# Linear attention of one layer: products of keys and values per token, cumulative sums by a triangle of ones, weighting and sums over features on VectorE

### Which function is being tuned?

```python
# x: layer norm of the residual, 16 sequences, T = 256 tokens, D = 128, h = 16 heads of 8
q = _heads(x @ Wq.T, h)
k = _heads(x @ Wk.T, h)
v = _heads(x @ Wv.T, h)
g = _heads(jax.nn.sigmoid(x @ Wg.T + bg), h)
qf = jax.nn.softplus(q) * (g + 1e-06)
kf = jax.nn.softplus(k)
kv = kf[..., :, None] * v[..., None, :]
kv_cum = jnp.cumsum(kv, axis=2)          # over tokens
z_cum = jnp.cumsum(kf, axis=2)
num = jnp.einsum('bhtd,bhtde->bhte', qf, kv_cum)
den = jnp.einsum('bhtd,bhtd->bht', qf, z_cum) + 1e-06
out = num / den[..., None]
out = out.transpose(0, 2, 1, 3).reshape(B, T, h * dh)
out = out @ Wo.T                          # added to the residual
```

### What does the change do?

The stage is written anew, with tokens on partitions throughout and all 16 sequences in one unrolled pipeline. Projections of a half's 128 tokens are one matmul of 512 columns (k, q, gate, v) and one of 128 for the gate's bias. VectorE forms, per token, the 8 x 128 products of keys and values (`kv`), beside them keys and queries. TensorE sums them over tokens by a triangle of ones, and for the second half adds the whole first half by a matrix of ones. VectorE multiplies the sums by the queries (`prod`), sums over the 8 features of a head in one reduction, and divides; the result is transposed back by TensorE, copied by ScalarE and projected. The sigmoid is now Exp(-Ln(1 + Exp(-g))) on ScalarE. GpSimd keeps only the layer norm's reciprocal root. The masks that the old form needed are no longer built. Below are the added lines; the removed ones are those of the class `Linear` shown above.

```diff
+        self.kv = sb("lkv", [P, 2, TT, LD + 2, D])
+        self.prod = sb("lprod", [P, TT, LD + 1, D])
+        self.red = sb("lred", [P, TT, LD + 1, LH])
+        self.inv = sb("linv", [P, TT, LH])
+        self.mag = sb("lmag", [P, 2, TT, 3, D])
+        self.o = sb("lo_tokens", [P, 2, TT, D])
...
+        proj, sums, even, turned = banks[0:2], banks[2:6], banks[6], banks[7]
+        den, y = even[:, 0:TT * D], even[:, TT * D:2 * TT * D]
+        HALF_V = LD // 2
...
+            def pe_project(pe, i):
+                pe.wait_ge(f.done, i + 1)
+                wait(pe, s["s_kv"], i)
+                wait(pe, s["s_eg"], i)
+                for t in range(TT):
+                    pe.matmul(proj[t][:, :], f.xnT[:, i % 2, t * P:(t + 1) * P],
+                              self.wT[:, 0:4, :].rearrange("p n d -> p (n d)"), start=True, stop=False)
+                    last = pe.matmul(proj[t][:, 2 * D:3 * D], self.ones[0:1, :], self.bg[0:1, :],
+                                     start=False, stop=True)
+                last.then_inc(s["s_proj"], 1)
+            def pe_sums(pe, i):
+                pe.wait_ge(s["s_kv"], i + 1)
+                kv = self.kv[:, i % 2, :, :, :]
+                for t in range(TT):
                     for n in range(2):
+                        wait(pe, s["s_prod"], 5 * (i - 1) + 2 * t + n + 1 if i else 0)
+                        bank = sums[2 * t + n][:, :]
+                        cols = slice(n * HALF_V, (n + 1) * HALF_V)
+                        if t:
+                            pe.matmul(bank, self.ones[:, :], kv[:, 0, cols, :].rearrange("p v d -> p (v d)"),
+                                      start=True, stop=False)
+                        pe.matmul(bank, self.tri[:, :], kv[:, t, cols, :].rearrange("p v d -> p (v d)"),
+                                  start=(t == 0), stop=True).then_inc(s["s_cum"], 1)
+                wait(pe, s["s_prod"], 5 * i)
+                wait(pe, s["s_x"], i - 1)
+                for t in range(TT):
+                    if t:
+                        pe.matmul(den[:, t * D:(t + 1) * D], self.ones[:, :], kv[:, 0, LD, :], start=True, stop=False)
+                    last = pe.matmul(den[:, t * D:(t + 1) * D], self.tri[:, :], kv[:, t, LD, :],
+                                     start=(t == 0), stop=True)
+                last.then_inc(s["s_cum"], 1)
+            def pe_back(pe, i):
+                pe.wait_ge(s["s_o"], i + 1)
+                pe.wait_ge(f.done, min(i + 4, B))
+                wait(pe, s["s_oT"], i)
+                for t in range(TT):
+                    last = pe.transpose(turned[:, T + t * P:T + (t + 1) * P], self.o[:, i % 2, t, :], f.ident[:, :])
+                last.then_inc(s["s_back"], 1)
+            def pe_out(pe, i):
+                pe.wait_ge(s["s_oT"], i + 1)
+                wait(pe, s["s_x"], i)
+                wait(pe, s["s_prod"], 5 * (i + 1))
+                for t in range(TT):
+                    last = pe.matmul(y[:, t * D:(t + 1) * D], self.oT[:, i % 2, t * P:(t + 1) * P], self.wT[:, 4, :],
+                                     start=True, stop=True)
+                last.then_inc(s["s_y"], 1)
+            @block.tensor
+            def _(pe):
+                for i in range(-3, B):
+                    if 0 <= i + 1 < B:
+                        pe_sums(pe, i + 1)
+                    if i + 3 < B:
+                        pe_turn(pe, i + 3)
+                    if 0 <= i:
+                        pe_back(pe, i)
+                        pe_out(pe, i)
+                    if i + 3 < B:
+                        pe_project(pe, i + 3)
...
+            def act_features(act, i):
+                mag = self.mag[:, i % 2, :, :, :]
+                act.wait_ge(s["s_proj"], i + 1)
+                wait(act, s["s_qf"], i - 1)
+                for t in range(TT):
+                    last = act.activation(mag[:, t, 0:2, :].rearrange("p c d -> p (c d)"), proj[t][:, 0:2 * D],
+                                          ACT.Abs)
+                last.then_inc(s["s_mag"], 1)
+                for t in range(TT):
+                    last = act.activation(mag[:, t, 2, :], proj[t][:, 2 * D:3 * D], ACT.Exp, scale=-1.0)
+                last.then_inc(s["s_eg"], 1)
+                act.wait_ge(s["s_mag"], 2 * i + 1)
+                act.activation(mag[:, :, 0:2, :].rearrange("p t c d -> p t (c d)"),
+                               mag[:, :, 0:2, :].rearrange("p t c d -> p t (c d)"), ACT.Exp, scale=-1.0) \
+                   .then_inc(s["s_mag"], 1)
+                act.wait_ge(s["s_mag"], 2 * i + 2)
+                act.wait_ge(s["s_eg"], i + 1)
+                flat = mag.rearrange("p t c d -> p (t c d)")
+                act.activation(flat, flat, ACT.Ln, bias=1.0).then_inc(s["s_ln"], 1)
+                act.wait_ge(s["s_ln"], i + 1)
+                act.activation(mag[:, :, 2, :], mag[:, :, 2, :], ACT.Exp, scale=-1.0).then_inc(s["s_sig"], 1)
+            @block.scalar
+            def _(act):
+                for i in range(-3, B):
+                    if i + 3 < B:
+                        act_xnT(act, i + 3)
+                    if 0 <= i:
+                        act_back(act, i)
+                    if i + 3 < B:
+                        act_features(act, i + 3)
...
+            def dve_weigh(dve, i):
+                queries = self.kv[:, i % 2, :, LD + 1, :]
+                dve.wait_ge(s["s_qf"], i + 1)
+                wait(dve, s["s_red"], i)
+                for t in range(TT):
+                    for n in range(2):
+                        dve.wait_ge(s["s_cum"], 5 * i + 2 * t + n + 1)
+                        dve.tensor_tensor(self.prod[:, t, n * HALF_V:(n + 1) * HALF_V, :],
+                                          sums[2 * t + n][:, :].rearrange("p (v d) -> p v d", d=D),
+                                          queries[:, t:t + 1, :].broadcast_to([P, HALF_V, D]), ALU.mult) \
+                           .then_inc(s["s_prod"], 1)
+                dve.wait_ge(s["s_cum"], 5 * (i + 1))
+                wait(dve, s["s_y"], i)
+                dve.tensor_tensor(self.prod[:, :, LD, :], den.rearrange("p (t d) -> p t d", d=D), queries, ALU.mult) \
+                   .then_inc(s["s_prod"], 1)
+            def dve_reduce(dve, i):
+                dve.wait_ge(s["s_prod"], 5 * (i + 1))
+                dve.tensor_reduce(self.red[:, :, :, :].rearrange("p t v h -> p (t v h)"),
+                                  self.prod[:, :, :, :].rearrange("p t v (h e) -> p (t v h) e", e=LD),
+                                  mybir.AxisListType.X, ALU.add).then_inc(s["s_red"], 1)
+                dve.wait_ge(s["s_red"], i + 1)
+                dve.tensor_scalar(self.inv[:, :, :], self.red[:, :, LD, :], LEPS, None, ALU.add) \
+                   .then_inc(s["s_eps"], 1)
+                dve.wait_ge(s["s_eps"], i + 1)
+                dve.reciprocal(self.inv[:, :, :], self.inv[:, :, :]).then_inc(s["s_inv"], 1)
+                dve.wait_ge(s["s_inv"], i + 1)
+                wait(dve, s["s_back"], i - 1)
+                for t in range(TT):
+                    last = dve.tensor_tensor(self.o[:, i % 2, t, :].rearrange("p (h v) -> p h v", v=LD),
+                                             self.red[:, t, 0:LD, :].rearrange("p v h -> p h v"),
+                                             self.inv[:, t, :, None].broadcast_to([P, LH, LD]), ALU.mult)
+                last.then_inc(s["s_o"], 1)
+            def dve_features(dve, i):
+                dve.wait_ge(s["s_ln"], i + 1)
+                wait(dve, s["s_cum"], 5 * (i - 1))
+                for t in range(TT):
+                    last = dve.scalar_tensor_tensor(
+                        out=self.kv[:, i % 2, t, LD:, :].rearrange("p c d -> p (c d)"), in0=proj[t][:, 0:2 * D],
+                        scalar=0.0, in1=self.mag[:, i % 2, t, 0:2, :].rearrange("p c d -> p (c d)"),
+                        op0=ALU.max, op1=ALU.add)
+                last.then_inc(s["s_soft"], 1)
+                dve.wait_ge(s["s_soft"], i + 1)
+                for t in range(TT):
+                    last = dve.tensor_tensor(
+                        self.kv[:, i % 2, t, 0:LD, :].rearrange("p v (h e) -> p v h e", e=LD),
+                        proj[t][:, 3 * D:4 * D].rearrange("p (h v) -> p v h", v=LD)[:, :, :, None]
+                        .broadcast_to([P, LD, LH, LD]),
+                        self.kv[:, i % 2, t, LD:LD + 1, :].rearrange("p o (h e) -> p o h e", e=LD)
+                        .broadcast_to([P, LD, LH, LD]), ALU.mult)
+                last.then_inc(s["s_kv"], 1)
+                dve.wait_ge(s["s_sig"], i + 1)
+                queries = self.kv[:, i % 2, :, LD + 1, :]
+                dve.scalar_tensor_tensor(out=queries, in0=self.mag[:, i % 2, :, 2, :], scalar=LEPS, in1=queries,
+                                         op0=ALU.add, op1=ALU.mult).then_inc(s["s_qf"], 1)
+            def dve_add(dve, i):
+                dve.wait_ge(s["s_y"], i + 1)
+                here = f.x[:, slot(i), :]
```

(194 more changed lines are left out.)

3 lines of the change are left out of this document (removed).

### Where does the old version spend its time?

How to read it: one execution, slowest core, us unless ns; L and a number is a source line. 1 busy time by engine, 2 the same in 40 slices (tenths; PEclk the granted TensorE clock), 3 DMA queues, 4 the chain that set the end, 5 groups by cost and what they waited for, 6 DMA issues and landing times. The chain is left out here.

```text
span 4617.9 us, 90251 instructions
## 1 busy us (share of the span) xinstructions
PE 3832.6 (83%) x22026; PEld 2720.1 (59%) x22026; DVE 3846.5 (83%) x22176; ACT 2192.0 (47%) x7588; POOL 2581.5 (56%) x4937
## 2 busy tenths in 40 slices
PE   5888888888888888888888888888888679889688
PEld 3555565555655555556555555655565458656477
DVE  4999999999999999999999999999999332556522
ACT  2555555555555555555555555555555233322133
POOL 2767766776776666767766676667667320111210
PEclk8888778878887778878888787777878589777599
DMA  2111111111111111111111111111111100000000
GB/s 81 31 27 27 26 26 26 27 30 30 26 31 24 28 26 26 26 26 26 32 26 28 26 26 26 26 26 26 26 26 28 40 1 1 1 1 1 1 1 19
DMA packets 176316, 110.29 MB, mean 24 GB/s; under 512 B 74418, under 2 KB 172852, under 8 KB 175796
## 3 DMA queue, kind: packets, MB, share of 16 engines
q1 hardware_dynamic: 175796, 104.51, 11.5%
HBM read 16.39 MB, written 2.10 MB: 4 GB/s over the span
## 5 line engine op out<-in xcount | busy, mean ns | idle before, releaser
L739 DVE MATCH_REPLACE8 left<-top,left 128x112 f32<-128x112 f32 (+17 forms) x5408 | 1409.0, 266 | 0.0
L753 DVE MAX8 top<-left 128x8 f32<-128x112 f32 (+18 forms) x5600 | 1368.4, 283 | 3.4
L669 ACT COPY pT<-bank 128x128 f32<-128x128 f32 (+11 forms) x1536 | 346.7, 265 | 947.7 <-PE bank L597 939.7
L597 PE MATMUL bank<-spost,e 128*128 128x128 f32 (+15 forms) x2816 | 593.7, 348 | 126.0 <-POOL spost L859 125.9
L590 PE MATMUL bank<-gathered,pre 128*128 128x40 f32 (+31 forms) x2048 | 535.4, 386 | 81.5 <-DMA gathered<-dots 51.5
L857 POOL TENSOR_TENSOR rtotal<-total,minus_one 128x2 f32<-128x2 f32 x512 | 384.7, 751 | 384.4 <-ACT e_early L660 189.5
L597 PEld LDWEIGHTS bank<-spost,e 128*128 128x128 f32 (+15 forms) x2816 | 396.8, 197 | 322.3 <-POOL spost L859 165.0
L842 POOL TENSOR_SCALAR below<-mixed,top 128x136 f32<-128x136 f32 (+8 forms) x576 | 566.2, 995 | 0.0
L590 PEld LDWEIGHTS bank<-gathered,pre 128*128 128x128 f32 x2048 | 376.1, 225 | 190.6 <-issue 94.3
L859 POOL TENSOR_SCALAR spost<-post,rtotal 128x128 f32<-128x128 f32 x1024 | 392.6, 394 | 124.1 <-PE bank L597 77.8
L739 DVE MATCH_VALUE_LOAD left<-top,left 128x8 f32 x5408 | 401.0, 74 | 5.0
(11 more groups left out here) (208 smaller groups left out, 7305.9 us busy)
## 6 DMA issues: line engine op xcount, KB each, us to landing
gathered<-dots SPq DMA_DIRECT2D x32, 144.0 KB
gathered<-dots SPq DMA_DIRECT2D x32, 140.0 KB
gathered<-dots SPq DMA_DIRECT2D x32, 136.0 KB
gathered<-dots SPq DMA_DIRECT2D x32, 132.0 KB
v<-in_mem_v SPq DMA_DIRECT2D x32, 128.0 KB, 2.3
gathered<-dots SPq DMA_DIRECT2D x32, 128.0 KB
ew<-in_ew SPq DMA_DIRECT2D x16, 256.0 KB, 5.5
gathered<-dots SPq DMA_DIRECT2D x32, 124.0 KB
```

The costliest lines, as they stand in the source:

```text
L597: last = nc.tensor.matmul(post_bank[n % 2][base(k):base(k) + m, k * P:(k + 1) * P], powers(n)[:, j:j + m], spost[:, n % 2, :], start=True, ...
L669: last = act.copy(pT[half][k][rows, :, at:at + ROWS], post_bank[n % 2][rows, k * P:(k + 1) * P].rearrange("p (h i) -> p h i", i=ROWS))
L739: at[n] = link(dve.match_replace(to, top[:, n % TOPS, r - 8:r], remaining(n, r - 8), TAKEN))
L753: found = dve.max(top[:, n % TOPS, r:r + 8], remaining(n, r))
```

### How long did it take before?

| | |
|---|---|
| median of 3 runs (lowest to highest) | 4603.15 us (4594.7 to 4610.32) |
| the profiled execution's own time | 4619.63 us |
| its span | 4617.9 us |
| busy PE, PEld | 3832.6 us (83%), 2720.1 us (59%) |
| busy DVE, ACT, POOL | 3846.5 us (83%), 2192.0 us (47%), 2581.5 us (56%) |
| mean granted clock of TensorE | 0.798 |

### Did it help?

The edit saved 2.9% of the run time.

The change makes the kernel faster: 4461.94 us (median of 4 runs, 4439.36 to 4466.74) against 4598.92 us before (4585.93 to 4610.32, 4 runs), a ratio of 0.9708 with a 95% interval of 0.9664 to 0.9752.

A forecast was written before the change was run, and what follows sets the result against it. TensorE at a reduced clock was taken to bound the stage before, VectorE after. A sequence falls from 20.1 to 14 us, 15 x (20.1 - 14) = 92 us, so 4603 - 92 = 4511, put at 4510 us; range 4480 to 4570 us.

The forecast's parts named there:

- The bound before: Old linear attention stage: TensorE bounds at a reduced clock, busy 18.70 of 20 us at mean grant 0.76; VectorE busy 14.31.
- The bound after: New linear attention stage: VectorE becomes the bound, about 13 us a sequence with links; TensorE some 10 to 11 at full grant.
- The time of a sequence: New linear attention stage: 14 us a sequence, where the old form took 20.1 us with its drain included.
- VectorE's work: New stage, per sequence: operations estimated at about one nanosecond an element and 0.16 us fixed, 12.3 us in all.
- links between engines: New stage, per sequence: links between VectorE's operations bring its 12.3 us to about 13 us.
- dips of the granted clock: New stage: mostly full grant, with dips where TensorE waits for the reduction and products; about 13 becomes 14 us a sequence.
- the stage's gain: Linear attention stage: 15 x (20.1 - 14) = 92 us saved, all of it on the path.
- fill and drain, taken as unchanged: Ends of the linear attention stage: about as much fill as before, so no gain or loss counted there.
- The clock: TensorE in the new stage: mostly full grant expected, as the expert layer holds 1.00 at 17.15 busy of 20 us.
- The forecast's way to the other side: New stage: grant stays at half, 21.5 us a sequence with TensorE's waits, ending at 4624 us; slower overall got chance 0.04.

### Why was the prediction right in kind and too small in size?

**What the outcome rests on.** The linear attention stage went from 351.8 to 219.3 us, 132.5 of the 137 us. The main cause is the length of one sequence's round: 18.8 us before, set by TensorE at a granted clock of 0.76 in the mean, 11.5 us after, set by VectorE with TensorE at 1.00. Over 16 sequences that is 16 x (18.83 - 11.48) = 118 us. The drain between the old form's two passes adds 27 us: with one pass of sixteen in place of two of eight the old form's stage took 324.9 us. Against them stand 12 us outside the steady rounds: 219.3 - 16 x 11.48 = 35.6 us, against 324.9 - 16 x 18.83 = 23.6. These are in part a longer fill and drain of the new pipeline, in part first rounds of the old one that took only 15 to 16 us.

How the round's 18.83 - 11.48 = 7.35 us divide can be said in part. With the old form's score matmuls over all 128 rows in place of 32 the grant was 1.00 and the round took 16.55 us, so 2.28 us are what the clock gives back, already less the dearer scores, and the other 5.07 us are the leaner work at full grant on both sides. But the gain hangs on the clock: with the new form's sums over 32 rows the grant was 0.50 and the round took 20.3 us, longer than the old form's 18.8 at its mixture of both.

**The bound before: right.** TensorE at a mixture of both clocks was named as the bound, busy 18.70 of 20 us at a mean grant of 0.76. That the clock was part of the price is shown: with the old form's score matmuls over all 128 rows in place of 32, TensorE had more to do and the grant was 1.00, and the stage fell by 40.8 to 311.0 us.

**The bound after: right, by a small margin.** VectorE was forecast to take over, and it works without a wait in the steady part, 19.65 of 20 us. With the matmuls by the matrix of ones left out, a fifth of TensorE's columns, the stage stayed at 221.1 us; the grant fell as well there, but several rounds kept exactly their 11.47 us. With half of the reduction left out, 1.2 us of VectorE a sequence, the stage fell to 207.8, and a round to 11.06 us, where TensorE's own chain took over. The two engines stand only 0.4 us a round apart.

**The time of a sequence: the step that failed.** The prediction put VectorE's work at 12.3 us, added 0.7 for links between engines, and 1.0 for dips of the granted clock: 14 us a sequence. The mean step was 11.8 us and the steady round 11.48. All three terms were too large. The operations one by one were sized well: their mean durations add up to 12.6 us. But the records of operations with no wait between them overlap at their ends: the four weightings of 0.68 us took 2.45 us together, not 2.71, and the whole round is 1.2 us shorter than the sum. The links cost nothing, as no wait of VectorE is left in the steady timeline. The dips did not come: every steady window had a grant of 1.00. Over 15 steps (14 - 11.8) x 15 = 33 us, most of the 40 by which the stage's gain was underrated; the other 7 are fill and drain, taken as unchanged: 50.1 us outside the 15 steps before, 42.9 after.

**The clock: the right side, in part by luck.** Full grant had been inferred from the expert layer, which holds 1.00 with TensorE busy 17.15 of 20 us. That inference is weak: with the new form's sums over 32 rows instead of 128, TensorE was busy 19.03 of 20 us at a grant of 0.50, and the stage took 326.6 us. The forecast's way to the other side, half grant and 21.5 us a sequence for a total of 4624 us, priced that case too high: the round measured 20.3 us, and the stage stayed 25 us below that of the kernel before. That remainder is the drain between the two passes, and no gain of the new form: the old form in one pass took 324.9 us. By the Trainium skill, TensorE: Matmul & The Clock Gate, What's actually happening, the monitor that gates the clock grants it by half or in full, and nothing between. The durations agree: one record of a sum took 592 ns in the new form, and 1056 ns in the median over 32 rows at a grant of 0.50, where the shortest took 586.

**Scatter.** The stage began between 3910 and 3961 us in the eight traces, behind attention code that all of them share. That scatter of 51 us is as large as a third of the gain, and single runs of the whole kernel say little of differences below it.

### What carries over to other kernels?

Where one engine works without a wait, its round is the distance between two starts of the same operation, not the sum of mean durations: here 11.5 against 12.6 us, an error of 18 us over 16 sequences. Before adding matmuls of few rows or giving them up, look at the granted clock behind them and price it: getting it back saved 41 us of this stage in the old form although the matmuls themselves got dearer, and losing it would have cost 107 us in the new one. And take both engines' rounds before tuning the new bound, as halving VectorE's longest operation gave 0.42 us of the 1.20 that it saved.

### What did the runs show of the hardware that was not expected?

- The same columns and instructions over 32 rows instead of 128 changed TensorE's grant from 1.00 to 0.50, while its busy share in the profile rose from 17.7 to 19.0 of 20 us.
- A single 128-row matmul of 128 columns between score matmuls of 32 rows in turn on four row groups ended their running side by side: alone a score matmul took 1.12 us at full grant and 2.07 at half, where three together had taken 1.13 at full, and eight fillers a sequence made the stage 184 us longer.
- TensorE busy without a gap did not keep its full clock: in the kernel before, 2 us windows with 2.00 us busy stood at a grant of 0.50, behind score matmuls over 32 rows.
- The reduction was not dearer per element than a product of two tensors: 2553 ns for 2304 elements against 1219 for 1024, 1.11 and 1.19 ns an element.
